# A token tower with routed experts on one core: the moments of both norms leave TensorE, outer products alternate row halves, a new order in TensorE's step, turn of y one block later

## The chip, the cores and the metric

One Trainium2 chip; the program runs on one of its cores. The metric is the device time of one execution in microseconds (us). Lower is better. Engines are called PE (TensorE), PEld (TensorE's weight loads), ACT (ScalarE), DVE (VectorE), POOL (GpSimd) and SP (SyncE).

## The reference, cut to what matters

The input x has 8 images of 64 channels and 4096 tokens. A first stage makes an embedding h of 64 features for each token, then comes a causal linear attention with 8 heads of 8 dimensions, then a layer of 8 experts of which each token takes two.

```python
h = silu(x) @ W_base.T + sigmoid(x * bases) @ W_spline.T + biases
n = (h - mean(h)) / sqrt(var(h) + 1e-5)            # over the 64 features
q, k, v = split(n @ w_qkv)                         # 8 heads of 8
for chunk in chunks:                               # 128 tokens each
    scores = (q @ k.T) * mask
    o = scores @ v + (q * q_dec) @ S
    S = blk * S + (k * k_dec).T @ v
h = h + o @ w_proj + b_proj
n = (h - mean(h)) / sqrt(var(h) + 1e-5)
gate = n @ Wg + bg                                 # 8 logits, the two highest count
out = h + sum over the two experts of softmax weight * (gelu(n @ W1 + b1) @ W2 + b2)
```

## The kernel before, in words

Everything is float32, apart from one-hot rows of the routing in bfloat16. The program has two stages with a table between them.

**Stage of the groups.** A group is one chunk of 128 tokens of four images (4 tiles of 128 tokens by 64 features), and there are 64 groups. Each engine runs its own hand-written list of `step` (lines 414, 547, 673, 897 and 1178), and a step works on seven groups at once: `f` is the newest (its x is turned into features), `v = f-1` is embedded, `u = f-2` has its moments, its q, k and v and its state, `a = f-3` has its scores and its heads, `w = f-4` its second norm and its gate, `z = f-5` its bucket, `y = f-6` is scattered to memory. The order of the work on an engine is the order of the calls in `step`; between engines there are semaphores, of which a call waits for those named at its head. `groups` peels 12 steps, then loops over 4 steps at a time in 12 turns (`Fori`), then peels the last 10.

TensorE's step before: `moments(u)` (L1033) multiplies `embed_T` and its square `square_T` with `tile_mean_sb`, 2 columns a product, which gives mean and mean square of 512 tokens. `turn_h2(w)` (L1023) turns the tokens of the second norm. `project_in(u)` (L1042 for q and k, L1046 for k and v). `gate(w)` has gate logits with the mean (L1079, 18 columns) and the mean square (L1081, 2 columns). `turn_h(u)` (L1087) turns `embed_plus_T`. Then come `scores(a)` (L1066), `embedding(v)` (L1123), `outer(u)` (L1099 for the decayed state, then L1106: 8 products of 64 rows by 64 columns, first four on the rows of sub-chunk 0, then four on those of sub-chunk 1), `rank(z)` (L1131, L1135), `heads(a)` (L1156, L1165), `carry(u)` (L1113), `project(a)` (L1173) and `count_group(z)` (L1142, L1146), which waits until DVE has read the ranks (`picked`, L888).

DVE's step: `deviations(u)` (L773 to L783, four operations on 4 columns), `decay_qk(u)` (L794, L800), `gate_spread(w)` (L839 to L845), `mask_scores(a)` (L808), `find_member(z)` (L880), `gate_experts(w)` (L851 to L874), `own_heads(u, 0)` (L821, `state_mid`), `add_attention(a)` (L830, writes `sent`), `own_heads(u, 1)` (L821, `state`), `place(z)` (L888 to L895). ACT's step: `copy_h2` with its square (L655, L656), `copy_qkv` (L623, L629), `copy_h` (L639), features, `copy_embed` with three results (L607 to L609), `copy_heads` (L647). POOL takes two powers (L523, L532) and scatters the rows (L543).

**Stage of the experts.** The rows lie in memory sorted by pair of experts; 92 blocks of 512 rows are loaded with the weights of their pair. TensorE's `block_step(k)` is `up(k)` (L1232), `down(k-1)` (L1244), `turn_x(k+1)` (L1219), `turn_y(k-1)` (L1254). ACT's is four Gelus (L706), `copy_x(k+1)` (L699) and `copy_y(k-1)` (L715). DVE's `weigh(k-1)` (L973 to L985) sums the two experts, and POOL's `store(k-1)` (L572) scatters 4 times 128 rows to the output. `SLOTS = 6` blocks of buffers stand for rows and weights, and the loop over the blocks has 6 in its body.

Of the kernel before, what the change touches and what calls it, by code (L numbers as in the profile page):

```python
# [50 lines left out]
SLOTS = 6  # L51
# [50 lines left out]
def build_tower(nc, x, front_w, front_scale, front_bias, wqk, wkv, wproj, bproj, slope_cols, slope_rows, slope_keys,  # L102
# [3 lines left out]
    with ExitStack() as ctx:  # L106
# [14 lines left out]
        embed_plus_bias = sb("embed_plus_bias", [P, 1])  # L121
        bproj_sb = sb("bproj_sb", [P, 1])
# [39 lines left out]
        embed_plus_T = sb("embed_plus_T", [P, 2 * CHUNK])  # L162
        square_T = sb("square_T", [P, 2 * CHUNK])
        minus_half = sb("minus_half", [P, TILES])
        mean_sb = sb("mean_sb", [P, TILES])
        mean2 = sb("mean2", [P, TILES])
# [18 lines left out]
        h2_square_T = sb("h2_square_T", [P, 2 * CHUNK])  # L185
        gate_sb = sb("gate_sb", [P, TILES * (EXPERTS + 2)])
# [63 lines left out]
        GATE = slice(2 * TILES, 2 * TILES + TILES * (EXPERTS + 2))  # L250
# [16 lines left out]
        moments_ready = sem("moments_ready")  # L267
        var_step = sem("var_step")
# [21 lines left out]
        h2_copied = sem("h2_copied")  # L290
        gate_ready = sem("gate_ready")
# [32 lines left out]
        VAR = 4  # L324
# [36 lines left out]
        def blocks(eng, step):  # L361
            lead = SLOTS
            loops = (BLOCKS - lead) // SLOTS - 1
            for c in range(lead):
                step(blk(c))
            with eng.Fori(0, loops) as i:
                for c in range(lead, lead + SLOTS):
                    step(blk(c, i))
            for c in range(lead + SLOTS * loops, BLOCKS + 1):
                step(blk(c))  # L370

        def two(u):
# [3 lines left out]
            (front_scale_sb, front_scale), (front_w_sb, front_w), (front_b_sb, front_bias), (ident, identity),  # L376
            (bproj_sb, bproj),
        ]
        loads = [
# [85 lines left out]
        def _(pool):  # L465
# [51 lines left out]
            def deviation(u):  # L517
                found, used = values(pool, u.count(VAR, 3), u.back(2).count(1))
                pool.wait_ge(loaded, ALL_LOADED)
                pool.wait_ge(var_step, found)  # L520
# [56 lines left out]
            def block_step(k):  # L577
                if k.back(1).exists:
                    store(k.back(1))
# [4 lines left out]
        def _(act):  # L584
# [15 lines left out]
            def copy_embed(v):  # L600
                act.wait_ge(embed_ready, v.count(1))
                if v.back(1).exists:
                    act.wait_ge(kv_ready, v.back(1).count(1))
                    act.wait_ge(h_turned, v.back(1).count(1))
                    act.wait_ge(moments_ready, v.back(1).count(1))
                ps = front_ps[:, 0, EMBED]
                sc.activation(embed_T[:, :], ps, ACT.Identity, bias=embed_bias[:, 0:1]).then_inc(embed_done, 1)  # L607
                sc.activation(square_T[:, :], ps, ACT.Square, bias=embed_bias[:, 0:1]).then_inc(embed_done, 1)
                sc.activation(embed_plus_T[:, :], ps, ACT.Identity, bias=embed_plus_bias[:, 0:1])\  # L609
                    .then_inc(embed_done, 1)  # L610

            def copy_qkv(u):

                act.wait_ge(kv_ready, u.count(1))
                act.wait_ge(var_step, u.count(VAR))
# [19 lines left out]
            def copy_h(u):  # L635
                act.wait_ge(h_turned, u.count(1))
                if u.back(2).exists:
                    act.wait_ge(h2_done, u.back(2).count(1))
                sc.activation(h[two(u)][:, :, :].rearrange("p (j i) c -> p j i c", j=2),  # L639
                              front_ps[:, 0, TURNED].rearrange("p (i j c) -> p j i c", i=2, j=2), ACT.Copy)\  # L640
                    .then_inc(h_copied, 1)

# [8 lines left out]
            def copy_h2(w):  # L651
# [4 lines left out]
                sc.activation(h2_square_T[:, :], front_ps[:, 0, TURNED], ACT.Square).then_inc(h2_copied, 1)  # L656
# [16 lines left out]
            def step(t):  # L673
                f, v, u, a, w, z, y = stages(t)
                if w.exists:
                    copy_h2(w)
                if u.exists:
                    copy_qkv(u)
                    copy_h(u)
# [50 lines left out]
        def _(dve):  # L730
# [18 lines left out]
            ve.tensor_tensor(embed_plus_bias[:, :], embed_bias[:, :], bproj_sb[:, :], ALU.add)  # L749
# [608 lines left out]
```

## Time and profile before

| | us |
|---|---|
| median of 3 runs | 2029.14 |
| lowest, highest | 2009.82, 2037.71 |
| profiled execution | 2022.64 |
| its span, first to last instruction | 2020.8 |
| busy in the span: PE, DVE, ACT, POOL | 1689.2, 800.5, 710.9, 845.7 |
| mean granted TensorE clock over the span | 0.731 of full speed |

In the rows of the trace, times are from the span's start. A row of the timeline gives start, duration, engine, line, operation, what is written and read with its shape, and how many; in brackets stands the idle time of the engine before it and what ended it. PE's and PEld's counts are of instructions, of which a float32 product has two (a transpose has one). PEclk 1.00 is 2.4 GHz and 0.50 is 1.2 GHz.

### The profile page before, as it was taken

What the parts mean: (1) busy time and instruction counts of PE and PEld (TensorE: products, weight loads), DVE (VectorE), ACT (ScalarE), POOL (GpSimd) and SP (SyncE); (2) the same over time, 40 slices, a digit from 0 to 9 for tenths busy, and PEclk for the clock granted to TensorE, in tenths of its full rate; (3) what the DMA queues carried; (4) which work ended last, traced back from release to release, by engine and by line L of the source; (5) the groups of instructions that cost most, each with busy time, mean ns of one, the idle gap of its engine ahead of it and who ended that gap; (6) DMA issues with size and microseconds to landing.
All of it is one profiled execution on the core that took longest, in us unless ns stands there. A gap on an engine that the chain in (4) does not pass through costs nothing.

```text
span 2020.8 us, 65829 instructions
## 1 busy us (share of the span) xinstructions
PE 1689.2 (84%) x25564; PEld 1235.2 (61%) x25564; DVE 800.5 (40%) x3321; ACT 710.9 (35%) x1655; POOL 845.7 (42%) x1222
## 2 busy tenths in 40 slices
PE   5999989898988988898988988997188888888886
PEld 3777767677766767677776766776044444444443
DVE  2544434443434344343334434444233343433433
ACT  3322223222323223222222223221055555555554
POOL 1233324332333333233233324333246666666666
PEclk9865566565557567555557657656599999999999
DMA  2111111111111111111111111111344333333331
GB/s 55 37 34 36 30 34 34 32 29 32 35 32 35 29 38 35 30 35 29 31 32 35 31 29 42 29 24 24 104 118 117 110 107 114 101 108 111 115 102 37
DMA packets 99971, 109.83 MB, mean 54 GB/s; under 512 B 21952, under 2 KB 71783, under 8 KB 99728
## 3 DMA queue, kind: packets, MB, share of 16 engines
q1 hardware_dynamic: 79760, 88.42, 16.1%
q0 software_dynamic: 19968, 17.66, 3.5%
q8 instruction: 215, 3.52, 0.7%
q14 instruction: 28, 0.23, 0.0%
HBM read 67.45 MB, written 25.39 MB: 46 GB/s over the span
## 4 chain that ended last, share of the span: by engine, by line
PE 82%; issue 5%; DVE 5%; ACT 4%; SPq 2%; POOL 0%; DMA 0%; ACTq 0%; DVEq 0%; POOLq 0%
PE score_ps L1232 9%; PE qkv_ps L1244 9%; PE score_ps L1066 8%; PE qkv_ps L1106 8%; PE front_ps L1123 6%; PE score_ps L1165 6%; PE score_ps L1033 4%; PE qkv_ps L1099 4%; PE qkv_ps L1042 3%; PE score_ps L1156 3%; ACT y_T L715 3%; PE front_ps L1254 3%; PE qkv_ps L1113 3%; PE front_ps L1023 3%; PE qkv_ps L1046 3%
## 5 line engine op out<-in xcount | busy, mean ns | idle before, releaser
L572 POOL DMA_INDIRECT out<-result,rows x368 | 363.1, 987 | 219.2 <-issue 137.0
L523 POOL TENSOR_TENSOR rstd<-var,minus_half 128x4 f32<-128x4 f32 x64 | 66.6, 1041 | 598.4 <-DVE var L779 598.4
L543 POOL DMA_INDIRECT scratch<-sent,dest x256 | 259.1, 1012 | 76.0 <-issue 76.0
L706 ACT ACTIVATE hidden<-score_ps,weights 128x512 f32<-128x512 f32 x368 | 223.1, 688 | 169.4 <-PE score_ps L1232 169.4
L808 DVE TENSOR_TENSOR probs<-score_ps,decay_mask 128x512 f32<-128x512 f32 x256 | 159.0, 684 | 168.6 <-PE score_ps L1066 168.6
L1232 PE MATMUL score_ps<-x_T,weights 64*128 64x256 f32 x1472 | 185.4, 391 | 2.0 <-ACT x_T L699 1.7
L973 DVE TENSOR_TENSOR weighted<-front_ps,rows 128x512 f32<-128x512 f32 x92 | 63.6, 692 | 309.7 <-PE front_ps L1254 309.7
L1106 PEld LDWEIGHTS qkv_ps<-v_pad,k_dec 64*128 64x128 f32 x1024 | 155.6, 295 | 41.6 <-issue 41.6
L830 DVE SCALAR_TENSOR_TENSOR sent<-score_ps,rstd,h 128x64 f32<-128x64 f32 x256 | 55.0, 278 | 317.7 <-PE score_ps L1173 317.7
L1066 PE MATMUL score_ps<-qk_heads 8*64 8x64 f32 x8192 | 169.2, 305 | 11.8 <-DVE gate_sb L839 4.2
L1244 PE MATMUL qkv_ps<-hidden,weights 128*64 128x512 f32 x736 | 178.2, 605 | 0.0
L1066 PEld LDWEIGHTS score_ps<-qk_heads 8*64 8x64 f32 x8192 | 147.0, 188 | 42.4 <-issue 20.3
L1106 PE MATMUL qkv_ps<-v_pad,k_dec 64*128 64x64 f32 x1024 | 166.8, 392 | 0.0
L647 ACT ACTIVATE heads_T<-score_ps 128x256 f32<-128x256 f32 x64 | 24.6, 384 | 372.3 <-PE score_ps L1165 372.3
L1232 PEld LDWEIGHTS score_ps<-x_T,weights 64*128 64x128 f32 x1472 | 136.1, 188 | 30.8 <-issue 16.2
L1254 PE MATMUL front_ps<-ident,y_T 128*128 128x128 f32 x368 | 60.4, 287 | 96.4 <-ACT y_T L715 96.4
L1123 PE MATMUL front_ps<-feat,front_w_sb 128*64 128x256 f32 x512 | 126.9, 642 | 5.8 <-ACT feat L598 4.5
L1165 PE MATMUL score_ps<-probs,v_pad 64*32 64x64 f32 x8192 | 123.0, 290 | 0.3 <-issue 0.3
L655 ACT ACTIVATE h_T<-front_ps 128x256 f32<-128x256 f32 x64 | 24.6, 384 | 273.6 <-PE front_ps L1023 273.6
L1165 PEld LDWEIGHTS score_ps<-probs,v_pad 64*32 64x32 f32 x8192 | 108.7, 135 | 7.2 <-issue 0.5
L1254 PEld LDWEIGHTS front_ps<-ident,y_T 128*128 128x128 f32 x368 | 38.6, 140 | 119.4 <-ACT y_T L715 119.4
L607 ACT ACTIVATE embed_T<-front_ps,embed_bias 128x256 f32<-128x256 f32 x64 | 30.3, 474 | 229.7 <-PE front_ps L1123 229.7
(158 smaller groups left out, 2864.9 us busy)
## 6 DMA issues: line engine op xcount, KB each, us to landing
weights<-in_bucket_weights SPq DMA_DIRECT2D x92, 388.0 KB, 3.4
xin<-in_x SPq DMA_DIRECT2D x128, 128.0 KB, 2.8
qk_heads<-qk_T SPq DMA_DIRECT2D x256, 64.0 KB
rows<-scratch SPq DMA_DIRECT2D x92, 140.0 KB, 2.1
out<-result,rows POOLq DMA_INDIRECT x368
scratch<-sent,dest POOLq DMA_INDIRECT x256
scratch<-padding_sb SPq DMA_DIRECT2D x29, 140.0 KB, 2.0
padding_sb<-in_padding SPq DMA_DIRECT2D x1, 140.0 KB, 2.2
```

Of the source, the lines that this page charges most:

```text
L543: gp.indirect_dma_start(out=scratch[:, :], out_offset=bass.IndirectOffsetOnAxis(ap=dest[two(y)][:, b:b + 1], axis=0), in_=sent[y.slot][:, ...
L572: gp.indirect_dma_start(out=out.rearrange("b t c -> (b t) c"), out_offset=bass.IndirectOffsetOnAxis(ap=ids, axis=0), in_=result[two(k)][:, ...
L706: sc.activation(hidden[two(k)][n][:, :].rearrange("p (q i t) -> p i q t", q=2, i=2), up_ps[:, 2 * (n // 2):2 * (n // 2) + 2, 2 * P * (n % ...
L808: ve.tensor_tensor(probs[r][:, :, :, :].rearrange("p b g t -> p b (g t)"), score_ps[:, r, :].rearrange("p (b k) -> p b k", b=TILES), bc(de ...
L1033: last = te.matmul(score_ps[:, 3, 4 * n + 2 * i:4 * n + 2 * i + 2], of[:, CHUNK * i:CHUNK * (i + 1)], tile_mean_sb[:, :], start=True, stop ...
L1066: last = te.matmul(score_ps[SUB * s:SUB * (s + 1), r, cols], qk_heads[two(a)][dims, 2 + g, tokens], qk_heads[two(a)][dims, g, tokens], sta ...
L1106: last = te.matmul(qkv_ps[:, s, C * b:C * (b + 1)], k_dec[two(u)][keys, b, :], v, start=s == 1 and b == 0, stop=s == 0, skip_group_check=True)
L1123: last = te.matmul(front_ps[C * j:C * (j + 1), 0, EMBED], front_w_sb[:, n, :], feat[two(v)][n][:, 2 * CHUNK * j:2 * CHUNK * (j + 1)], star ...
L1165: last = te.matmul(score_ps[at:at + 32, s, cols], v_pad[two(a)][keys, b, 4 * g + r, :], probs[r][keys, b, g, :], start=False, stop=r == 3, ...
L1232: last = te.matmul(up_ps[:, 2 * e + i, cols], weights[k.slot][part, UP_AT + P * n:UP_AT + P * (n + 1)], x_T[two(k)][part, :], start=True, ...
L1244: last = te.matmul(down_ps[C * e:C * (e + 1), :], weights[k.slot][:, at:at + C], hidden[two(k)][2 * e + half][:, :], start=half == 0, stop ...
L1254: last = te.transpose(token_ps[:, P * b:P * (b + 1)], y_T[two(k)][:, P * b:P * (b + 1)], ident[:, :])
```

## The change

1. The moments of the first norm leave TensorE. `turn_h` now turns `embed_T` itself into `score_ps` bank 3, at the start of the step; DVE takes `bn_stats` and `bn_aggr` of it (4 of each) and adds `b_proj` to it while it copies it to `h`, which ACT's `copy_h` did before. ACT's `copy_embed` writes one result in place of three.
2. The mean square of the second norm leaves TensorE. ACT takes 4 squares of 64 columns with a sum (`square_h2`), between `copy_h2` and `copy_qkv`. `gate` keeps 2 products of 4 and writes to another bank.
3. `outer` alternates the row halves: product by product, sub-chunk 0, sub-chunk 1.
4. TensorE's step has a new order, and `count_group` goes to the next step (group `y`). DVE's `gate_spread` stands ahead of `decay_qk`, and `find_member` ahead of `mask_scores`. `heads` waits for the masked scores in three parts.
5. In the stage of the experts `turn_y`, `weigh` and `store` come one block later (`k-2`), `turn_y` stands between `up` and `down`, and `SLOTS` is 8, so the loop's body has 8 blocks.

```diff
-SLOTS = 6
+SLOTS = 8
...
             def deviations(u):
-                mean, square = (score_ps[:, 3, 4 * n:4 * n + 4].rearrange("p (i j) -> p j i", i=2) for n in range(2))
...
+                by_tile = score_ps[:, 3, H].rearrange("p (i j c) -> p j i c", i=2, j=2)
+                dve.wait_ge(h_turned, u.count(1))
+                for b in range(TILES):
+                    last = ve.bn_stats(stats[:, b, :], by_tile[:, b // 2, b % 2, :])
+                last.then_inc(stats_done, 1)
...
+                ve.tensor_tensor(h[two(u)][:, :, :].rearrange("p (j i) c -> p j i c", j=2), by_tile,
+                                 bproj_sb[:, :].unsqueeze(1).unsqueeze(1).to_broadcast([P, 2, 2, C]), ALU.add)\
+                    .then_inc(h_copied, 1)
...
+                for b in range(TILES):
+                    last = ve.bn_aggr(moments[:, b, :], stats[:, b, :])
+                last.then_inc(moments_done, 1)
...
+            def square_h2(w):
+                act.wait_ge(h2_done, w.count(1))
...
+                for b in range(TILES):
+                    last = sc.activation(h2_square[:, b, :], sent[w.slot][:, b, H_AT:H_AT + C], ACT.Square,
+                                         scale=float(C) ** -0.5, accum_out=h2_mean_square[two(w)][:, b:b + 1])
+                last.then_inc(squares_done, 1)
...
             def outer(u):
-                for s in range(SUBS):
-                    if s == 0:
...
-                    for b in range(TILES):
+                for b in range(TILES):
+                    for s in range(SUBS):
...
             def heads(a):
-                pe.wait_ge(probs_done, a.count(4))
+                pe.wait_ge(probs_done, a.count(4, 2))
...
                 for r in range(4):
+                    if r >= 2:
+                        masked, = values(pe, a.count(4, r + 1))
...
+                        pe.wait_ge(probs_done, masked)
...
             def block_step(k):
                 if k.exists:
                     up(k)
+                if k.back(2).exists:
+                    turn_y(k.back(2))
                 if k.back(1).exists:
                     down(k.back(1))
                 if k.ahead(1).exists:
                     turn_x(k.ahead(1))
-                if k.back(1).exists:
-                    turn_y(k.back(1))
```

TensorE, from the last product of one step (`proj`, L1173) into the next, in the kernel before:

```order
L1173 MATMUL score_ps<-wproj_sb,heads_T 128x128 x2
L1142 MATMUL rank_ps<-member,not_before_bf 128x112
L1146 MATMUL rank_ps<-member,ones_bf 128x28 x6
L1033 MATMUL score_ps<-tile_mean_sb,embed_T 128x2 x2
L1033 MATMUL score_ps<-tile_mean_sb,square_T 128x2 x2
L1023 MATMUL front_ps<-ident,sent 64x128 x4
L1042 MATMUL qkv_ps<-embed_T,wqk_c 128x256 x2
L1046 MATMUL qkv_ps<-wkv_c,embed_T 128x128 x4
L1079 MATMUL score_ps<-wg_c,h_T 128x18
L1081 MATMUL score_ps<-tile_mean_sb,h_square_T 128x2
L1079 MATMUL score_ps<-wg_c,h_T 128x18
L1081 MATMUL score_ps<-tile_mean_sb,h_square_T 128x2
```

The same place in the changed kernel, up to the scores (L1059):

```order
L1165 MATMUL score_ps<-wproj_sb,heads_T 128x128 x2
L1078 MATMUL score_ps<-ident,embed_T 128x128 x2
L1026 MATMUL front_ps<-ident,sent 64x128 x4
L1130 MATMUL rank_ps<-member,not_before_bf 128x112
L1134 MATMUL rank_ps<-member,ones_bf 128x28 x6
L1035 MATMUL qkv_ps<-embed_T,wqk_c 128x256 x2
L1039 MATMUL qkv_ps<-wkv_c,embed_T 128x128 x4
L1069 MATMUL score_ps<-wg_c,h_T 128x18 x2
L1111 MATMUL front_ps<-feat,front_w_sb 64x256 x4
L1059 MATMUL score_ps<-qk_heads 64x64 x64
```

The turn of `embed_T` stands first and the counts (`rank_ps`) stand behind the turn of `sent`; the products of 2 columns are gone, and the embedding (L1111) stands ahead of the scores.

DVE at the start of a step, from the moments to the first mask, in the kernel before (`h_mean` and `h_var` are of the second norm, `gate_sb` holds the gate's logits):

```order
L773 COPY mean_sb<-score_ps 128x4
L775 TENSOR_TENSOR mean<-score_ps,mean_sb 128x4
L779 SCALAR_TENSOR_TENSOR var<-score_ps,mean 128x4
L783 RECIPROCAL rvar<-var 128x4
L794 TENSOR_TENSOR k_dec<-qkv_ps,k_decay 128x64x2
L800 TENSOR_TENSOR q_dec<-qkv_ps,q_decay 128x256
L794 TENSOR_TENSOR k_dec<-qkv_ps,k_decay 128x64x2
L800 TENSOR_TENSOR q_dec<-qkv_ps,q_decay 128x256
L839 COPY gate_sb<-score_ps 128x40
L841 TENSOR_TENSOR h_mean<-gate_sb 128x4
L845 SCALAR_TENSOR_TENSOR h_var<-gate_sb,h_mean 128x4
L808 TENSOR_TENSOR probs<-score_ps,decay_mask 128x512 x4
```

The same place in the changed kernel:

```order
L763 BN_STATS stats<-score_ps 128x6 x4
L767 TENSOR_TENSOR h<-score_ps,bproj_sb 128x256
L774 BN_AGGR moments<-stats 128x2 x4
L779 TENSOR_SCALAR var<-moments 128x4
L783 RECIPROCAL rvar<-var 128x4
L839 COPY gate_sb<-score_ps 128x36
L842 TENSOR_TENSOR h_mean<-gate_sb 128x4
L847 SCALAR_TENSOR_TENSOR h_var<-h_mean_square,h_mean 128x4
L794 TENSOR_TENSOR k_dec<-qkv_ps,k_decay 128x64x2
L800 TENSOR_TENSOR q_dec<-qkv_ps,q_decay 128x256
L794 TENSOR_TENSOR k_dec<-qkv_ps,k_decay 128x64x2
L800 TENSOR_TENSOR q_dec<-qkv_ps,q_decay 128x256
```

Nine new operations stand where four stood, and the three of `gate_spread` moved ahead of the four of `decay_qk`.

TensorE in the stage of the experts, one block and the start of the next, before the loop over the blocks, in the kernel before:

```order
L1232 MATMUL score_ps<-x_T,weights 128x256 x8
L1244 MATMUL qkv_ps<-hidden,weights 64x512 x4
L1219 MATMUL qkv_ps<-ident,normed 128x128 x2
L1254 MATMUL front_ps<-ident,y_T 128x128 x4
L1232 MATMUL score_ps<-x_T,weights 128x256 x8
```

And in the changed kernel:

```order
L1222 MATMUL score_ps<-x_T,weights 128x256 x8
L1244 MATMUL front_ps<-ident,y_T 128x128 x4
L1234 MATMUL qkv_ps<-hidden,weights 64x512 x4
L1209 MATMUL qkv_ps<-ident,normed 128x128 x2
L1222 MATMUL score_ps<-x_T,weights 128x256 x8
```

The turn of y (`front_ps` from `y_T`) moved from the end of a block to behind its first products, and it is now that of a block earlier; the turn of x (`normed`) is the last thing ahead of the next block's products.

## Rows read from the trace of the kernel before

**Rows 1.** The page: TensorE's granted clock in 40 equal slices of the span, in tenths

```profile
PEclk9865566565557567555557657656599999999999
```

**Rows 2.** Stretches: length, busy time of each engine, granted clock, DMA share, GB/s

```profile
39.90:1378.80 1338.90, 1194.12 (x22030) 958.57 (x22028) 556.10 (x2698) 377.32 (x1047) 447.36 (x783) 0.63 0.14 33
1465.10:2000.10 535.00, 438.59 (x2720) 234.38 (x2720) 208.30 (x449) 307.63 (x545) 350.08 (x355) 1.00 0.37 108
1013.54:1036.11 22.57, 20.99 (x356) 17.22 (x357) 8.78 (x43) 6.16 (x17) 7.45 (x13) 0.53 0.10 22
1232.88:1249.64 16.76, 14.61 (x364) 11.35 (x360) 8.90 (x45) 6.01 (x17) 7.46 (x13) 0.90 0.18 43
```

**Rows 3.** Timeline of a slow step on PE, 1013.54 to 1036.11 us

```profile
1013.54 1.01 PE L1033 MATMUL score_ps<-tile_mean_sb,embed_T 128*128 128x2 f32 x4 [3.62 <-issue]
...
1015.34 1.12 PE L1023 MATMUL front_ps<-ident,sent 128*64 128x128 f32 x8
...
1018.84 0.57 PE L1081 MATMUL score_ps<-tile_mean_sb,h_square_T 128*128 128x2 f32 x2
1019.27 0.59 PE L1079 MATMUL score_ps<-wg_c,h_T 128*128 128x18 f32 x2
...
1025.98 2.88 PE L1106 MATMUL qkv_ps<-v_pad,k_dec 64*128 64x64 f32 x16
...
1035.90 0.22 PE L1142 MATMUL rank_ps<-member,not_before_bf 128*128 128x112 bf16 x1 [1.57 <-DVE picked L888]
```

**Rows 4.** Timeline of a fast step on PE, 1232.88 to 1249.64 us

```profile
1232.88 0.59 PE L1033 MATMUL score_ps<-tile_mean_sb,embed_T 128*128 128x2 f32 x4
...
1233.85 0.66 PE L1023 MATMUL front_ps<-ident,sent 128*64 128x128 f32 x8
...
1237.39 2.24 PE L1066 MATMUL score_ps<-qk_heads 8*64 8x64 f32 x128 [0.55 <-DVE gate_sb L839]
1239.56 1.96 PE L1123 MATMUL front_ps<-feat,front_w_sb 128*64 128x256 f32 x8
1241.45 1.22 PE L1099 MATMUL qkv_ps<-state,decay_diag 128*128 128x256 f32 x2
1242.60 1.80 PE L1106 MATMUL qkv_ps<-v_pad,k_dec 64*128 64x64 f32 x16
```

**Rows 5.** Timeline of DVE in that fast step

```profile
1240.68 2.48 DVE L808 TENSOR_TENSOR probs<-score_ps,decay_mask 128x512 f32<-128x512 f32 x4 [2.95 <-PE score_ps L1066]
...
1245.16 0.42 DVE L821 TENSOR_TENSOR state_mid<-qkv_ps,same_head_sb 128x256 f32<-128x256 f32 x1
1247.99 0.86 DVE L830 SCALAR_TENSOR_TENSOR sent<-score_ps,rstd,h 128x64 f32<-128x64 f32 x4 [2.42 <-PE score_ps L1173]
```

**Rows 6.** Groups by line: busy us, mean ns of one | idle before

```profile
L1046 PE MATMUL qkv_ps<-wkv_c,embed_T 64*128 64x128 f32 x512 | 64.5, 398 | 0.0
L629 ACT ACTIVATE v_pad<-qkv_ps,rvar 128x64 f32<-128x64 f32 x256 | 67.5, 326 | 0.0
```

**Rows 7.** Who waited for whom, PE, 39.9 to 1378.8 us: total, times, longest

```profile
PE score_ps L1033 <- issue: 44.2, 11, 4.4
```

**Rows 8.** Chain that ended last, one block of the experts

```profile
1699.97 1.93 PE score_ps L1232 x16
1701.89 1.87 PE qkv_ps L1244 x8
1703.76 0.38 PE qkv_ps L1219 x2
...
1704.45 0.69 ACT y_T L715
...
1705.84 1.93 PE score_ps L1232 x16
```

**Rows 9.** Timeline of the same block: ACT's copy of x, and one scatter of POOL

```profile
1704.17 0.38 ACT L699 ACTIVATE x_T<-qkv_ps 128x256 f32<-128x256 f32 x1 [0.67 <-PE qkv_ps L1219]
...
1705.13 0.98 POOL L572 DMA_INDIRECT out<-result,rows  x1 [0.30 <-issue]
```

More of the change, by code:

```diff
@@ L184, in build_tower @@
         h2_T = sb("h2_T", [P, 2 * CHUNK])
-        h2_square_T = sb("h2_square_T", [P, 2 * CHUNK])
-        gate_sb = sb("gate_sb", [P, TILES * (EXPERTS + 2)])
+        h2_square = sb("h2_square", [P, TILES, C])
+        h2_mean_square = [sb(f"h2_mean_square{s}", [P, TILES]) for s in range(2)]
+        gate_sb = sb("gate_sb", [P, TILES, EXPERTS + 1])
         h2_mean2 = sb("h2_mean2", [P, TILES])
@@ L368, in blocks @@
                     step(blk(c, i))
-            for c in range(lead + SLOTS * loops, BLOCKS + 1):
+            for c in range(lead + SLOTS * loops, BLOCKS + 2):
                 step(blk(c))
@@ L603, in copy_embed @@
                     act.wait_ge(kv_ready, v.back(1).count(1))
[L604 to L609, printed above, removed]
+                sc.activation(embed_T[:, :], front_ps[:, 0, EMBED], ACT.Identity, bias=embed_bias[:, 0:1])\
                     .then_inc(embed_done, 1)
@@ L676, in step @@
                     copy_h2(w)
+                    square_h2(w)
                 if u.exists:
                     copy_qkv(u)
-                    copy_h(u)
                 if z.exists:
@@ L834, in gate_spread @@
             def gate_spread(w):
+                mean = gate_sb[:, :, EXPERTS]
                 dve.wait_ge(gate_ready, w.count(1))
@@ L1025, in turn_h2 @@
                 last.then_inc(h2_turned, 1)
-            def moments(u):
-                pe.wait_ge(embed_done, u.count(3))
-                if u.back(2).exists:
-                    pe.wait_ge(probs_done, u.back(2).count(4))
-                for n, of in ((0, embed_T), (1, square_T)):
-                    for i in range(2):
-                        last = te.matmul(score_ps[:, 3, 4 * n + 2 * i:4 * n + 2 * i + 2],
-                                         of[:, CHUNK * i:CHUNK * (i + 1)], tile_mean_sb[:, :], start=True, stop=True)
-                last.then_inc(moments_ready, 1)
             def project_in(u):
@@ L1186, in step @@
                 if w.exists:
-                    gate(w, u)
-                if u.exists:
-                    turn_h(u)
+                    gate(w)
+                if v.exists:
+                    embedding(v, w)
                 if a.exists:
                     scores(a, w, u)
-                if v.exists:
-                    embedding(v, u)
                 if u.exists:
@@ L1323 @@
         "wproj": on_diagonal(f["L0_attn_w_proj"]),
-        "bproj": twice(f["L0_attn_b_proj"][:, None]),
+        "bproj": rows(f["L0_attn_b_proj"]),
         "slope_cols": by_row[:, None],
```

137 lines of the change are left out of this document (63 added, 74 removed).

## The prediction

> **What bounds the kernel now.** I read the clock first. In the stage of the groups TensorE gets tenths of 5 to 7, in the stage of the experts 9 to 10 [rows 1]. Then the stretches: the 62 steps from 39.9 to 1378.8 us take 1338.9 us, with TensorE busy for 1194 of them at a mean clock of 0.63; the experts take 535.0 us at 1.00 [rows 2]. DVE, ACT and POOL are busy for less than half of the groups, so TensorE's list of work, at the clock it gets, sets the end there. Two whole steps show what the clock is worth: 22.57 us at 0.53, 16.76 us at 0.90, with the same work [rows 2]. TensorE is busy 93% of the slow one, so being busy is not what raises the clock. What a busy engine streams differs: a moment or a mean square loads a full 128 by 128 array of weights for 2 columns. Then I read one slow and one fast step instruction by instruction [rows 3, 4], DVE beside them [rows 5], what PE waits for [rows 7], and the chain of a block of the experts [rows 8, 9]. There the chain is TensorE's list and then y's copy by ACT, for which TensorE sits idle.
>
> **The change in a slow step** (clock 1.2 GHz; starts of rows, so that the pipeline's tails aren't counted). Moments: 1015.34 - 1013.54 = 1.80 us gone. Mean squares: one is 1019.27 - 1018.84 = 0.43, two 0.86 gone. Outer products: 2.88 us for 8 products [rows 3]. Their new cost has no row. L1046 alternates halves already: 256 products in 64.5 us are 0.25 each at the mean clock, for 128 columns [rows 6], where these take 0.36 for 64. So 8 alternated ones cost no more than 2.0, and no less than half of 2.88, 1.4. I take 1.7, the middle: 1.1 gone (bounds 0.9 and 1.4; nothing if the halves don't overlap at all).
>
> The Trainium skill, "TensorE: Matmul & The Clock Gate", under "Part 3: Packing small matmuls — row/col tiling", says that a weight load overlaps a running product only where the row group differs, and that products in distinct row groups run together. By it a pair costs about what one does, 1.4 for the eight, 0.3 below what I take.
>
> The wait for `picked` at the step's end is 1.57 [rows 3] and goes, as the counts stand behind two other calls now. What is late next is `sent`: DVE writes it first (0.86) and then state and picked, whose pitches are some 0.33 each, so the turn of `sent` would wait 1.57 - 0.66 = 0.9, and the turn of `embed_T` (0.6, moved, not new) covers 0.6 of it. 1.2 gone. In sum 1.80 + 0.86 + 1.1 + 1.2 = 5.0, so 22.6 becomes 17.6.
>
> **In a fast step.** In the 16.76 us the embedding (1.89) and the decayed state (1.15) still ran at 1.2 GHz [rows 4]; at 2.4 they halve, which gives 16.76 - 1.5 = 15.2 before, wholly fast. Of it go the moments (0.97), two mean squares (0.44), 40% of the outer products (0.7 of 1.73), and 1.47 of wait, in whose place stand 0.9 - 0.3 = 0.6. The scores wait 0.55 for `gate_sb` [rows 4]; the embedding stands between them and the gate now, so that goes. Together 0.97 + 0.44 + 0.7 + 0.9 + 0.55 = 3.5. A new wait comes. From the first mask to the end of `state_mid` DVE needs 1245.58 - 1240.68 = 4.9 us [rows 5], all queued behind the scores; TensorE has, between the scores and `carry`, decayed state 0.6, outer 1.0, ranks 0.3, heads 0.7 + 1.4 = 4.0. `carry` waits 0.9, and behind it the projection and the next step. So 15.2 - 3.5 + 0.9 = 12.6.
>
> **What I cost at nothing.** DVE's nine new operations: PSUM reads of 64 columns (0.28 for L830's kind, 4 in 0.86) and small ones. They run beside `turn_h2`, the counts and `project_in`. If that cover fails, they delay `decay_qk` and `outer` by 0.5 to 1 us. ACT's four squares: 0.326 is the nearest row (64 columns, L629) [rows 6], 1.3 together, beside 1.1 + 2.0 of `project_in` in a slow step and 1.1 in a fast one, and then gate, embedding and scores (3.5 fast) stand between `kv_ready` and `outer`, against 2.2 of copies. ACT gets rid of two results of the embedding and a copy, 1.3 us. No DMA is added but a wider `b_proj` at the start. The stall of 44.2 us in 11 turns of the loop [rows 7] stays: a body of four steps still has about 2750 PE instructions in place of 2850. The blocks' body grows from 360 to 480; its turn costs 0.1 now, and I leave it so.
>
> The Trainium skill, "Runtime: NRT & Kernel Launch", "Instruction fetch mechanics", gives PE room for 2048 instructions and warns that a taken branch beyond what is fetched stalls. By it 480 fits and 2750 doesn't. Were the longer body beyond it, 9 turns by 4.0 us would be 36 us.
>
> **The clock.** Here I choose. What leaves TensorE (moments, mean squares, a wait) streams next to nothing, and the outer products get denser. In the experts' stage it is idle for 18% of the time and keeps 1.00 [rows 2], with products of 256 and 512 columns. So I expect steps to stay fast once they are, except after each of the 11 stalls, which idle it for 4 us (the step right after the stall in rows 3 is at 0.53). 15 slow steps by 17.6 are 264, 47 fast by 12.6 are 592, the stalls 44: 900 in place of 1338.9, so 439 less.
>
> **Experts.** A block is 1705.84 - 1699.97 = 5.87. PE's own part is 1.93 + 1.87 + 0.38 + 0.60 for the turn of y = 4.8. y's copy has a block's time now, and its wait of 1.05 goes. What is late next is x's copy, which the turn of y hid: the turn of x (0.44) ends, ACT takes 0.38 [rows 9], two hops of 0.04, so 0.5 idle. 5.30 a block. POOL needs 4 × (0.98 + 0.30) = 5.1 [rows 9], just below. 91 × 0.57 = 52 less.
>
> **Sum.** 2022.6 (the profiled execution; its span and 1.8 around it) - 439 - 52 = 1532. It stands 0.3% under the median of the runs shown, which is within their spread, so I leave it at 1532.
>
> **Rivals.**
> A. The clock stays as mixed as now. For: it fell at most steps' ends with TensorE busy 93%, and three waits of 0.3 to 0.9 take the place of one of 1.5. Against: the experts' stage, and that nothing thin is left but the gate and the ranks. A mean step is (1338.9 - 44)/62 = 20.9 and loses 4.2, between 5.0 and 2.6; 62 × 4.2 = 260. 2022.6 - 260 - 52 = 1710.
> B. The other engines bind: halves that don't overlap (+0.7 to 1.1 a step), squares or `bn_stats` of twice their rows ahead of the copies that `outer` waits for. 62 × 1.3 = 80 more: 1610.
> C. Slower. `square_h2` stands in ACT's queue ahead of `copy_qkv`; `outer`, and all of TensorE behind it, waits for that. It hides under 2.0 + 0.9 + 1.9 + 2.2 = 7.0 of TensorE's work less 2.2 of copies in a slow step, 4.8. To end 2% over now (+41, and the 52 of the experts made up: 1.5 a step) it has to eat 5.0 + 4.8 + 1.5 = 11.3 us, 2.8 a square; at 3 us each it gives about 2110. Nine times the nearest row of 0.326, so 2 in 100.
>
> **Chances.** Forecast 0.72, A 0.18, B 0.08, C 0.02. If every step is fast and the halves overlap wholly: 62 × 12.4 + 44 = 813, that is 1445. The range goes from 1440 to 1700, which leaves out most of A and the 2 of C. Faster by over 2% (what a measurement of this kernel can tell from no change) 0.97, within 0.01, slower 0.02.
>
> **What would show it.** A granted clock near 0.9 in the groups (A: 0.65); steps of 12 to 13 us with a few of 17 to 18 behind the stalls; 8 outer products in 1.7 us at 1.2 GHz; `carry` waiting for `state_mid` by about 0.9, `turn_h2` for `sent` by 0.3 to 0.6; blocks of 5.3 us with 0.5 before `up` for x's copy. I am wrong if the clock stays, if `outer` waits for ACT or DVE, or if POOL holds the blocks above 5.3.

## The result, and the profile after

| | us |
|---|---|
| changed kernel, median of 4 runs (lowest, highest) | 1566.29 (1557.78, 1581.68) |
| kernel before, median of 4 runs beside it | 2023.39 |
| ratio, 95% interval | 0.7726, 0.7648 to 0.7804 |
| profiled execution of the changed kernel, its span | 1567.18, 1565.1 |
| mean granted clock over the span (before 0.731) | 0.869 |

It is faster by 23%, 34 us above the forecast of 1532. The ratios here and below leave out executions in the kernel's slower state, so they can differ a little from the quotient of the medians. The page's row of the granted clock, in the same 40 slices as in [rows 1]:

```profile
PEclk9999878778777796785978899659999999999998
```

Eights and nines have come among the sevens, but the groups are not at full clock. Stretches of the changed kernel, with the columns of [rows 2]: the 62 steps, the experts from the first `up` to the last, one fast step, and then a step that ends in a stall and the one behind it.

```profile
33.68:974.53 940.85, 822.76 (x21283) 645.80 (x21282) 595.04 (x3125) 349.40 (x1288) 446.53 (x783) 0.82 0.19 47
1050.58:1538.18 487.60, 437.50 (x2715) 236.04 (x2715) 207.85 (x449) 306.77 (x545) 357.89 (x350) 1.00 0.41 118
894.95:907.87 12.92, 11.76 (x345) 9.25 (x345) 9.68 (x51) 6.05 (x22) 7.28 (x13) 1.00 0.20 56
833.60:849.27 15.67, 11.52 (x346) 9.10 (x345) 11.55 (x59) 6.56 (x23) 7.44 (x13) 1.00 0.23 56
849.27:868.28 19.01, 17.51 (x344) 13.31 (x345) 7.93 (x43) 4.83 (x20) 7.44 (x13) 0.55 0.12 31
```

Of the 455.7 us by which the span is shorter, the 62 steps give 398.0 and the blocks 47.4; the head and the stretch between the stages give 16 more, and the tail takes 6 back. A mean clock of 0.82 says what part of the time ran at 1.2 GHz: (1 - 0.82) / 0.5 = 36%, or 339 us, where before it was 74% of 1338.9, or 991. I had forecast 15 slow steps of 17.6 us, 264, and a granted clock "near 0.9" where 0.82 was measured.

TensorE in the fast step, the counterpart of [rows 4]:

```profile
895.50 0.38 PE L1078 MATMUL score_ps<-ident,embed_T 128*128 128x128 f32 x2
896.61 0.66 PE L1026 MATMUL front_ps<-ident,sent 128*64 128x128 f32 x8 [0.73 <-DVE sent L830]
...
899.12 1.08 PE L1111 MATMUL front_ps<-feat,front_w_sb 128*64 128x256 f32 x8
900.14 1.92 PE L1059 MATMUL score_ps<-qk_heads 8*64 8x64 f32 x128
902.03 0.67 PE L1088 MATMUL qkv_ps<-state,decay_diag 128*128 128x256 f32 x2
902.63 1.11 PE L1095 MATMUL qkv_ps<-v_pad,k_dec 64*128 64x64 f32 x16
...
904.63 2.34 PE L1157 MATMUL score_ps<-probs,v_pad 64*32 64x64 f32 x128
907.34 0.70 PE L1101 MATMUL qkv_ps<-state_mid,decay_diag 128*128 128x256 f32 x2 [0.37 <-DVE state_mid L821]
907.87 0.61 PE L1165 MATMUL score_ps<-wproj_sb,heads_T 128*128 128x128 f32 x4
```

DVE in the same step (counterpart of [rows 5]), with the new work of the first norm:

```profile
897.51 0.62 DVE L763 BATCH_NORM_STATS2 stats<-score_ps 128x6 f32<-128x64 f32 x4
...
898.37 0.37 DVE L774 BATCH_NORM_AGGREGATE moments<-stats 128x2 f32<-128x6 f32 x4
...
902.57 2.48 DVE L808 TENSOR_TENSOR probs<-score_ps,decay_mask 128x512 f32<-128x512 f32 x4 [1.38 <-PE score_ps L1059]
...
906.87 0.41 DVE L821 TENSOR_TENSOR state_mid<-qkv_ps,same_head_sb 128x256 f32<-128x256 f32 x1
```

Two waits frame the step: at its start TensorE is idle for `sent`, near its end for `state_mid`. The second is longer than its 0.37, since `heads` (L1157) also paces itself by DVE's masks: its products take 2.34 us from 904.63 on, where they take 1.4 at this clock when nothing holds them (in the kernel before), behind masks that start at 902.57 and take 2.48. The scores wait for nothing, and the outer products take 903.67 - 902.63 = 1.04.

What TensorE waited for in the 62 steps: total, times, longest.

```profile
PE front_ps L1026 <- DVE sent L830: 37.6, 50, 0.8
PE score_ps L1078 <- issue: 32.1, 11, 3.3
PE front_ps L1026 <- issue: 17.2, 11, 2.4
PE qkv_ps L1101 <- DVE state_mid L821: 12.7, 19, 1.0
PE score_ps L1157 <- issue: 11.9, 12, 2.1
```

The wait for `picked` is gone. The loop's stall [rows 7] is now in two pieces, 32.1 + 17.2 = 49.3 us in 11 turns.

TensorE in one block of the experts, and POOL's scatters beside it:

```profile
1302.44 2.00 PE L1222 MATMUL score_ps<-x_T,weights 64*128 64x256 f32 x16 [0.55 <-ACT x_T L695]
1304.37 0.66 PE L1244 MATMUL front_ps<-ident,y_T 128*128 128x128 f32 x4
1304.96 1.94 PE L1234 MATMUL qkv_ps<-hidden,weights 128*64 128x512 f32 x8
1306.83 0.44 PE L1209 MATMUL qkv_ps<-ident,normed 128*128 128x128 f32 x2
```

```profile
1302.09 1.20 POOL L572 DMA_INDIRECT out<-result,rows  x1 [0.30 <-issue]
1303.59 0.98 POOL L572 DMA_INDIRECT out<-result,rows  x1 [0.30 <-issue]
1304.88 0.98 POOL L572 DMA_INDIRECT out<-result,rows  x1 [0.31 <-issue]
1306.17 0.98 POOL L572 DMA_INDIRECT out<-result,rows  x1 [0.30 <-issue]
1307.45 1.20 POOL L572 DMA_INDIRECT out<-result,rows  x1 [0.30 <-issue]
```

On TensorE 1.93 + 0.59 + 1.87 and 0.98 for the turn of x with the wait behind it are 5.37. (The 0.98 is that of the block before; behind the block shown the loop turns, and it is 1.08.) POOL's pitch is the same in this block, 1307.45 - 1302.09 = 5.36, and it has no pause. That doesn't say yet which of the two sets the pace. The traces of two kernels with the same code in this stage do: here 66 of the 368 scatters took over 1.1 us, in experiment 1 only 36, and there POOL waited for DVE's results in places, yet TensorE needed 487.60 us from the first `up` to the last in both. So TensorE's own chain, with ACT's copy of x in it, sets the pace of the blocks, and POOL keeps up with it but for a backlog at the end.

### The profile page after: what moved, and what is told of

It reads as the page before. It is cut to its first block and busy times, and to the rows that moved or that the text cites. A ratio compares the mean times of both kernels' runs of the same rounds, so it can differ in the third digit from the quotient of the medians.

```text
span 1565.1 us, 65067 instructions
## 1 busy us (share of the span) xinstructions
PE 1305.4 (83%) x24796; PEld 913.8 (58%) x24796; DVE 842.4 (54%) x3768; ACT 682.6 (44%) x1911; POOL 858.0 (55%) x1222
## 5 line engine op out<-in xcount | busy, mean ns | idle before, releaser
L572 POOL DMA_INDIRECT out<-result,rows x368 | 376.3, 1023 | 164.7 <-issue 164.4
L1059 PEld LDWEIGHTS score_ps<-qk_heads 8*64 8x64 f32 x8192 | 120.1, 146 | 43.9 <-issue 23.8
L1157 PE MATMUL score_ps<-probs,v_pad 64*32 64x64 f32 x8192 | 134.1, 265 | 12.3 <-issue 11.9
L1059 PE MATMUL score_ps<-qk_heads 8*64 8x64 f32 x8192 | 140.4, 252 | 4.2 <-issue 1.6
L1157 PEld LDWEIGHTS score_ps<-probs,v_pad 64*32 64x32 f32 x8192 | 113.2, 125 | 27.3 <-issue 16.1
L695 ACT ACTIVATE x_T<-qkv_ps 128x256 f32<-128x256 f32 x92 | 35.3, 384 | 150.3 <-PE qkv_ps L1209 150.3
L1095 PEld LDWEIGHTS qkv_ps<-v_pad,k_dec 64*128 64x128 f32 x1024 | 82.1, 238 | 28.5 <-issue 28.5
L1026 PE MATMUL front_ps<-ident,sent 128*64 128x128 f32 x512 | 50.8, 308 | 57.4 <-DVE sent L830 40.3
L1095 PE MATMUL qkv_ps<-v_pad,k_dec 64*128 64x64 f32 x1024 | 92.5, 333 | 0.4 <-issue 0.3
L619 ACT ACTIVATE qk_T<-qkv_ps 128x256 f32<-128x256 f32 x128 | 49.0, 383 | 90.5 <-DVE q_dec L800 36.9
L1111 PE MATMUL front_ps<-feat,front_w_sb 128*64 128x256 f32 x512 | 82.5, 450 | 4.5 <-ACT feat L598 4.5
L1234 PEld LDWEIGHTS qkv_ps<-hidden,weights 128*64 128x64 f32 x736 | 44.6, 136 | 68.1 <-issue 52.7
```

Of the source, the lines that this page charges most:

```text
L572: gp.indirect_dma_start(out=out.rearrange("b t c -> (b t) c"), out_offset=bass.IndirectOffsetOnAxis(ap=ids, axis=0), in_=result[two(k)][:, ...
L1059: last = te.matmul(score_ps[SUB * s:SUB * (s + 1), r, cols], qk_heads[two(a)][dims, 2 + g, tokens], qk_heads[two(a)][dims, g, tokens], sta ...
L1095: last = te.matmul(qkv_ps[:, s, C * b:C * (b + 1)], k_dec[two(u)][keys, b, :], v, start=s == 1 and b == 0, stop=s == 0, skip_group_check=True)
L1111: last = te.matmul(front_ps[C * j:C * (j + 1), 0, EMBED], front_w_sb[:, n, :], feat[two(v)][n][:, 2 * CHUNK * j:2 * CHUNK * (j + 1)], star ...
L1157: last = te.matmul(score_ps[at:at + 32, s, cols], v_pad[two(a)][keys, b, 4 * g + r, :], probs[r][keys, b, g, :], start=False, stop=r == 3, ...
L1234: last = te.matmul(down_ps[C * e:C * (e + 1), :], weights[k.slot][:, at:at + C], hidden[two(k)][2 * e + half][:, :], start=half == 0, stop ...
```

## The experiments

Each ratio is against the kernel before, run on the same chip, with its 95% interval. "Groups" is the time from DVE's first `sent` instruction to that of the last group, with the granted clock of that stretch: 954.7 us at 0.82 in the changed kernel, 1356.6 at 0.62 in the kernel before.

**1 and 2. No loop, so no stalls.** Both kernels with the loop over the steps written out:

```diff
-            with eng.Fori(0, loops) as i:
-                for c in range(lead, lead + PER):
-                    step(group(c, i))
...
+            for c in range(GROUPS + STAGES - 1):
+                step(group(c))
```

The changed kernel:

> The changed kernel with the stage of the groups written out, no loop over steps: the 11 turns of the loop, at each of which TensorE stands still for some 4.1 us in two pieces, are gone. Theory 1 (the stall also drops the granted clock, so that the step behind it takes 17.5 us in place of 13.1): 11 x (4.1 + 4.4) = 93 us less, about 1470, and a clock of 0.93 or more in the groups. Theory 2 (the clock is mixed for reasons inside the steps): 45 us less, about 1520, with as many slow steps as now.

1471.24 us (1467.37 to 1472.50), ratio 0.7261 (0.7207 to 0.7315); groups 861.5 at 0.90. That is 95 us less than the changed kernel, of which the stalls themselves were 49. The other half is the slow step behind each of them: by the granted clock (1 - 0.82) / 0.5 x 954.7 = 344 us of the groups ran at 1.2 GHz with the loop, (1 - 0.90) / 0.5 x 861.5 = 172 without it. The page's row:

```profile
PEclk9999989999989989997979986599999999999998
```

The kernel before:

> The kernel before with the same loop written out. Theory 1 (there the clock is held down by what a step holds, the thin products and the wait, not by the stalls): only the stalls go, 44 us less, about 1980, clock in the groups still 0.60 to 0.65. Rival (the stalls alone kept the clock down, and the changed order of the step mattered little): the clock rises above 0.8 and the time falls by 200 us or more.

1962.35 us, ratio 0.9727 (0.963 to 0.9825); groups 1299.4 at 0.63. Here it is worth 55 us (35 to 75), little more than the stalls' own 44, and the clock stayed where it was. So the stalls aren't what kept the clock down before; they cost a slow step only where the steps would otherwise be fast.

**3. The thin products put back.** The changed kernel with the two-column products of the kernel before, results not used. They are six a step, four ahead of the turn of `embed_T` and two in the gate, which the trace counts as 12 instructions (the expectation counts ten):

```diff
+                for n in range(2):
+                    for i in range(2):
+                        te.matmul(score_ps[:, 3, 2 * P + 4 * n + 2 * i:2 * P + 4 * n + 2 * i + 2],
+                                  embed_T[:, CHUNK * i:CHUNK * (i + 1)], tile_mean_sb[:, :], start=True, stop=True)
...
```

> The changed kernel with ten products of 2 columns per step put back on TensorE, eight ahead of the turn of embed_T and two in the gate (the moments and mean squares of before as far as TensorE goes; nobody reads them, nobody waits for them alone). Own time at full clock 1.4 us a step. Theory 1 (thin products also lower the clock): clock in the groups down from 0.86 to 0.75 or less, 62 x 1.4 = 87 us and some 60 to 100 more, 1710 to 1760. Rival (they cost their own time alone): 1650, clock unchanged; less than that where they fill the wait for sent.

1585.35 us, ratio 0.7819 (0.7753 to 0.7886); groups 972.4 at 0.81. Both expectations missed: 19 us, and the clock hardly moves. A fast step's start on TensorE shows why:

```profile
893.37 0.95 PE L1081 MATMUL score_ps<-tile_mean_sb,embed_T 128*128 128x2 f32 x8
894.19 0.41 PE L1084 MATMUL score_ps<-ident,embed_T 128*128 128x128 f32 x2
894.53 0.66 PE L1026 MATMUL front_ps<-ident,sent 128*64 128x128 f32 x8
```

The four take 894.19 - 893.37 = 0.82 us, and the wait of 0.73 for `sent` is gone: they stand in time that was idle anyway. Over the groups TensorE is busy for 70 us more and idle for 52 less. My reason for the clock ("streams next to nothing") has no support here: with the thin products or with an idle wait in their place, the clock is the same to 0.01. What is not shown is what these products do in the kernel before, where no such wait stands behind them; their removal alone was not tried.

**4. The outer products undone.** The changed kernel with `for s` outside `for b` in `outer` again.

> The changed kernel with the outer products back in the order of before (four on the upper row half, then four on the lower). Theory: eight take 1.54 us in place of 1.04 at full clock and 2.81 in place of 1.91 at half, 0.6 a step on the mean, 37 us, and a lower density costs some clock: 1605 to 1640. Rival (carry waits for DVE anyway, 0.37 to 0.9 us a step, so that the halves gained nothing): 1566 to 1580.

1614.50 us, ratio 0.7951 (0.7859 to 0.8043); groups 994.4 at 0.79. 48 us, as expected. The group of these products in this kernel and, below it, in the changed one:

```profile
L1095 PE MATMUL qkv_ps<-v_pad,k_dec 64*128 64x64 f32 x1024 | 132.9, 330 | 0.1
```

```profile
L1095 PE MATMUL qkv_ps<-v_pad,k_dec 64*128 64x64 f32 x1024 | 92.5, 333 | 0.4 <-issue 0.3
```

40 us of the 48 are their own. One product takes as long as before; they overlap.

**5. The counts put back to the step's end.** The changed kernel with `count_group(z)` behind `project(a)`, as before.

```diff
-                if y.exists:
-                    count_group(y)
...
+                if z.exists:
+                    count_group(z)
```

> The changed kernel with count_group back at the end of TensorE's step (group z), where it waits 1.5 us for the ranks to be read; the rest of the order stays. Theory 3, formed after the thin products turned out to cost nearly nothing (the clock hangs on the idle wait between two steps above all): the longer wait costs its own 0.8 to 0.9 us a step, 50 us, and the clock of the groups falls back to 0.65 to 0.75, 1700 to 1800 in all. Rival (the clock rose by the sum of many small things): own time and a little clock, 1610 to 1640.

1685.87 us, ratio 0.8326 (0.8271 to 0.838); groups 1071.1 at 0.78. 120 us, between the two expectations. Its longest wait in all, total, times and longest:

```profile
PE rank_ps L1130 <- DVE picked L890: 90.4, 60, 1.6
```

90 us of wait come back and the 37.6 for `sent` go, 53 net; the stall's two pieces are 68.5 in place of 49.3, and `heads` waits 10 longer. The rest, some 35 of the 116 us by which the groups are longer, is TensorE's busy time (868.1 in place of 833.2 us for the same instructions): products at a lower clock.

**6. The counts moved, alone.** The kernel before with that one call moved to the next step.

> The kernel before with count_group alone moved behind turn_h2 of the next step (group y), nothing else. The wait of 1.5 us goes. Theory 3: 62 x 1.4 = 87 us of wait, and the clock of the groups rises from 0.62 to about 0.74, which gives as much again or more: 1740 to 1850. Rival: 1935 to 1950 with the clock as it was.

1841.29 us, ratio 0.9089 (0.9032 to 0.9146); groups 1178.3 at 0.69. 182 us less, though the wait that it removes was 90. The groups here and, below them, in the kernel before:

```profile
56.69:1234.96 1178.27, 1091.38 (x22348) 881.20 (x22347) 557.19 (x2756) 370.81 (x1049) 462.39 (x808) 0.69 0.16 37
```

```profile
56.59:1413.18 1356.59, 1204.04 (x22348) 967.57 (x22347) 564.85 (x2756) 376.77 (x1049) 460.32 (x808) 0.62 0.14 33
```

The same 22348 instructions keep TensorE busy for 113 us less, which is the clock's part. Idle time falls by 66 and not by 90, since waits for the gate and for `sent` take some of its place. The time is within the 1740 to 1850 expected, the clock short of the 0.74.

**7. The outer products alternated, alone.** The kernel before with the changed kernel's `outer`.

> The kernel before with the alternated outer products alone. Eight take 1.91 in place of 2.81 us at half clock, 1.04 in place of 1.54 at full: 0.75 on the mean, 47 us, if nothing else moves: 1980. If density is what the clock wants, it rises somewhat and the time falls below 1950; if the shorter work between two idle waits counts, the clock may even fall and the time stays at 2000 to 2025.

1909.19 us, ratio 0.9414 (0.9352 to 0.9477); groups 1249.3 at 0.68. 114 us less. The group of these products here and, below it, in the kernel before:

```profile
L1104 PE MATMUL qkv_ps<-v_pad,k_dec 64*128 64x64 f32 x1024 | 106.2, 371 | 0.0
```

```profile
L1106 PE MATMUL qkv_ps<-v_pad,k_dec 64*128 64x64 f32 x1024 | 166.8, 392 | 0.0
```

They take 61 us less, part of it by the clock; the other 53 stand in lines that weren't touched, which run at a higher clock now. Over the groups TensorE's busy time falls by 114 us and its idle time doesn't (160 us, 153 before). Why alternated products are granted more clock, these traces don't show.

**8. DVE's `own_heads(u, 0)` ahead of `gate_experts(w)`**, in the changed kernel, so that `carry` needn't wait for the gate's 15 small operations.

```diff
-                if w.exists:
-                    gate_experts(w)
                 if u.exists:
                     own_heads(u, 0)
+                if w.exists:
+                    gate_experts(w)
```

> The changed kernel with own_heads(u, 0) ahead of gate_experts(w) in DVE's list, so that state_mid no longer stands behind 1.9 us of gate work. carry waited 0.4 us or more for it in the fast steps. Theory (a fast step, 12.9 to 13.1 in every variant so far, is bound by the chain scores, masks, gate_experts, state_mid, carry, project, sent): fast steps fall to 12.2 to 12.6 and the total by 15 to 35, 1530 to 1550. Rival (bound elsewhere, or gate_experts becomes late for the next step): 1560 to 1575.

1565.10 us (1549.80 to 1568.78), ratio 0.7708 (0.765 to 0.7767); groups 956.9 at 0.83. The wait for `state_mid` is gone and most of the fast steps take 12.3 to 12.6 us in place of 12.9 to 13.1, yet the total is the same. Some of the gain came back as longer `issue` waits in `heads` (19.1 in place of 11.9) and at the loop's turn (34.8 + 19.3 in place of 49.3), 12 us. For the rest the traces show only this: 28 of the 63 steps are wholly at full clock where 21 were (from one turn of `sent` to the next), but the others take 16.9 us on average in place of 16.0. What makes them longer stays open.

**9. The experts' part alone**, on the kernel before.

> The kernel before with part 5 of the change alone (turn_y, weigh and store one block later, turn_y between up and down, SLOTS 8). Theory: the two stages don't touch each other, so this part is worth what the trace of the changed kernel shows for its blocks, 47 us less over 91 blocks (5.88 to 5.36 a block) and 6 us more at the end, where POOL has a backlog: 2023 - 41 = 1982 (1972 to 1992), with the groups' stretch as before (1339 to 1357 us for the 62 steps). Rival: part of the 47 us came from the groups ending earlier or from rows being scattered in another rhythm; then the block stays above 5.5 us here and the time above 1995.

1983.17 us, ratio 0.9844 (0.9731 to 0.9957), which is 31 us less (9 to 54) where 41 were expected. The expectation of unchanged groups was missed: in the profiled execution, the longest of the four, they took 1375.6 us where the kernel before took 1356.6, with the same code, so the total alone would prove little. The stretch from the first `up` to the last is that of the changed kernel to 0.2 us and settles it:

```profile
1483.66:1971.42 487.76, 437.82 (x2715) 236.25 (x2715) 207.87 (x449) 307.19 (x545) 358.12 (x350) 1.00 0.42 118
```

**10. The turn of x ahead of `down`**, in the changed kernel, so that ACT's copy of x is hidden.

```diff
-                if k.back(1).exists:
-                    down(k.back(1))
                 if k.ahead(1).exists:
                     turn_x(k.ahead(1))
+                if k.back(1).exists:
+                    down(k.back(1))
```

> The changed kernel with turn_x between turn_y and down, so that ACT's copy of x is hidden behind the 1.9 us of down. Theory: POOL's scatters hold the block as well as TensorE's list (4 x (0.98 + 0.30) + 0.22 and one scatter of 1.20 make 5.37 us), so the block stays at 5.3 to 5.37 us and the time within 8 us of the changed kernel's 1566, while the wait for x_T (50 us) goes over into another wait of TensorE or ACT. Rival: the chain through TensorE and ACT alone holds it, and POOL has slack: TensorE's own list is 1.93 + 0.59 + 0.44 + 1.87 = 4.83, POOL's 5.1 is next, so the block falls to 5.1 and the time by 91 x 0.25 = 23 us, to 1543.

1581.39 us, ratio 0.7858 (0.7817 to 0.7899): not faster. The wait for `x_T` turned into another one,

```profile
PE front_ps L1244 <- DVE weighted L976: 62.1, 70, 1.8
```

and from the first `up` to the last it is 488.1 us, as in the changed kernel. POOL's scatters in the loop:

```profile
1307.31 1.24 POOL L572 DMA_INDIRECT out<-result,rows  x1 [0.30 <-issue]
1308.85 1.22 POOL L572 DMA_INDIRECT out<-result,rows  x1 [0.30 <-issue]
1310.37 0.98 POOL L572 DMA_INDIRECT out<-result,rows  x1 [0.30 <-issue]
1311.66 0.98 POOL L572 DMA_INDIRECT out<-result,rows  x1 [0.30 <-issue]
1312.95 1.22 POOL L572 DMA_INDIRECT out<-result,rows  x1 [0.31 <-issue]
```

5.64 us in this block: now two scatters of four take 1.2. The blocks are no longer alike. After the first two, TensorE takes 4.6 us for each of 14 blocks, its own list at last; then it is made to wait, and POOL's scatters, from the first to the last, take 500.8 us in place of the changed kernel's 495.0. So with TensorE's chain loosened POOL holds the stage, and hiding TensorE's wait buys nothing. Of the 15 us more, none is in this stage but some 6 of its tail: the groups took 969.6 us in the profiled run, with the same code there as in the changed kernel's 954.7. So two kernels can differ by 15 us in the groups with no edit that explains it, and experiments 3 and 8 have to be read with that margin.

**11. No loop and `own_heads` first together.**

> The changed kernel with its groups' loop written out AND own_heads(u, 0) ahead of gate_experts(w) on DVE. With the loop, own_heads first made fast steps 12.2 to 12.5 us in place of 12.9 to 13.1, and the total did not move. Theory: the total did not move because the steps behind the stalls got longer and more of them ran at 1.2 GHz; without stalls the 0.6 us a step are kept in most steps: 1471 - 62 x 0.55 = 1437 (1425 to 1450), groups' clock 0.90 or above. Rival: a shorter wait in one place only moves the clock's fall to other steps, whether there are stalls or not: 1471 within 8 us, and a groups' clock of 0.87 or below.

1457.97 us (1456.78 to 1460.75), ratio 0.7253 (0.7216 to 0.7289); groups 851.3 at 0.90. 13 us under experiment 1, whose ratio it can't be told from. Steps wholly at full clock take 12.4 in place of 13.1, but there are only 30 of them of 63 (29 in experiment 1). Neither expectation holds: the mean clock isn't lower, but of 0.6 us a step (37 in all) only 10 arrive; the others are lost in the steps that have a part at 1.2 GHz. (Those take 14.3 us on average here, 14.1 in experiment 1.) It has the lowest median of this study.

**12. Counts moved and outer products alternated**, on the kernel before.

> The kernel before with two parts of the change: count_group moved to the next step (alone: 182 us less, groups' clock 0.69) and outer with alternated row halves (alone: 114 us less, clock 0.68). Theory: both work through the clock and their gains add up or do a little more, since each makes the next fast step likelier: 2023 - 296 = 1727 (1690 to 1745), groups' clock 0.74 or above; what is then left to the changed kernel's 1566 is 47 of the experts and some 110 of moments, mean squares, own waits and order. Rival: the two prevent the same falls of the clock, so together they give little more than the larger one alone plus the outer products' own time of 47: 1795 or more, clock 0.71 or below.

1791.31 us, ratio 0.893 (0.884 to 0.9021); groups 1126.4 at 0.69. The rival holds: 50 us over the counts alone, about the outer products' own time. The steps have become alike, most of them 17.0 to 17.3 us at a mean clock of 0.70, and a wait that was rare before comes in nearly each of them:

```profile
PE score_ps L1066 <- DVE gate_sb L839: 25.2, 44, 0.6
PE score_ps L1066 <- DVE h_mean L841: 8.3, 14, 0.6
```

```profile
414.65 1.90 PE L1066 MATMUL score_ps<-qk_heads 8*64 8x64 f32 x128 [0.51 <-DVE gate_sb L839]
416.49 1.98 PE L1120 MATMUL front_ps<-feat,front_w_sb 128*64 128x256 f32 x8
```

The scores start at 2.4 GHz (1.90 us) and the embedding runs at 1.2 (1.98): in 52 of the 63 steps the clock falls within the scores, right behind this wait, and in 3 within the wait itself. That the wait is what brings it down was not tried by itself. In the changed kernel the embedding stands between gate and scores and the wait is gone. Of the 225 us from here to the changed kernel, 172 are in the groups: TensorE's busy time falls by 199 us and its idle time rises by 27. Of the 199, 99 are the thin products that leave; the embedding takes 42 less, the outer products 27, the decayed state 23 and the scores 15, with the same instructions at a higher clock. Which of the other edits raises it there (moments and squares off TensorE, this order, `heads` in parts) was not taken apart.

## Why the prediction was right, and where it was off

**The mechanism.** That TensorE's list at the clock it gets bounds the groups, and that the change shortens the list and raises the clock, held: 398 us came from the 62 steps, 439 forecast. The reason given for the higher clock has no support from the runs, and that the clock still came out near the forecast is in part luck.

**The slow step, 17.6.** Measured 19.01 - 1.48 = 17.53 in the step behind a stall, at 0.55 (1.48 is the stall's second piece in it). Held, with two errors that cancelled: the outer products take 1.91 at 1.2 GHz, near the upper bound of 2.0 and not the 1.7 chosen, and the 0.3 of wait for `sent` that the sum kept is hidden by the stall here.

**The pair of halves.** The outer products took 1.91 at 1.2 GHz and, at 2.4, 1.04 where the kernel before takes 1.54 in its steps at full clock: two thirds, not half. The Trainium skill, "TensorE: Matmul & The Clock Gate", "Part 3: Packing small matmuls — row/col tiling", lets a pair cost about what one does, by which the prediction estimated 1.4 for the eight; for float32 products of 64 columns this trace doesn't agree.

**The fast step, 12.6.** Measured 12.92, and 13.1 in the middle. Outer products 1.0 as forecast, and the scores' wait went. The mis-sized terms are the waits: `sent` 0.73 (0.6), and DVE's masks, which hold `heads` and then `carry` for some 1.3 (0.9): 907.34 - 904.63 = 2.71 for products that were put at 1.4. The chain behind it was sized rightly: 907.28 - 902.57 = 4.7 us from the first mask to the end of `state_mid`, forecast 4.9.

**Moments gone, 1.80 slow and 0.97 fast.** They did go, but in the changed kernel, experiment 3 shows, most of that is not a gain: without them TensorE waits for `sent`. The sum had the 0.6 in, and so came out right; but to put the products back costs 19 us of 457.

**The wait for `picked`.** Of the parts tried alone the largest: 182 us (experiment 6), or 120 if undone (5). The prediction had 0.9 to 1.2 a step for it, some 60 us, and the rest came with the clock.

**The clock, where I chose.** "Steps stay fast once they are, except after the stalls" was half right. Experiment 1 shows the stalls with their slow steps (95 us for 11). But with no stall at all only 29 of 63 steps (from one `sent` to the next) are wholly at full clock, so other falls remain, and 339 us ran at 1.2 GHz, not 264. The reason given, products of 2 columns, fails in the changed kernel (3) and is untested in the kernel before. What the runs show in its place: the clock is lower with the wait of 1.5 us at each step's seam (5: 0.78 for 0.82; 6: 0.62 for 0.69) and with outer products that aren't alternated (4: 0.79 for 0.82; 7: 0.62 for 0.68). A wait of 0.5 us ahead of the scores goes with a fall in most steps of experiment 12. What raises the clock from the 0.69 of experiment 12 to 0.82 stays open.

**At nothing.** ACT's squares took 897.60 to 898.65, 1.05 us with a readout of 0.19 behind each, and nothing waited for them. DVE's list there has eleven operations where four stood; they run from 897.51 to 899.25, beside `project_in`, the gate and the start of the embedding, and the outer products don't wait for them. Rivals B and C had no part. The two stalls' pieces together are 49, not 44: 5 more.

**Experts.** 5.37 a block, not 5.30: the wait for x's copy is 0.47 in the blocks ahead of the loop, which do take 5.29, and 0.55 within the loop. POOL was named as the sign of being wrong above 5.3, but it isn't what holds the blocks (487.60 us with 66 long scatters and with 36). It is nearer than "just below", since some scatters take 1.20 and not 0.98, and it leaves a backlog (tail 27 us, 21 before), for 41 in place of 52 (9, 10). The longer body of 480 instructions costs 0.1 at its turn, as before.

**The sum.** Off by 41 in the steps (5 of stalls, some 17 in waits, the rest clock) and 10 in the experts, less 16 in the head and between the stages, which I had left out: 35, and 1567 is what was profiled.

## What to carry to other kernels

Read what a wait costs in clock as well as in time: here a wait of 1.5 us at the end of each step was 90 us of idle time and 182 us of the kernel. Before pricing an instruction that leaves an engine, look for what that engine waits for next; thin products in front of a wait were nearly free (19 us, little above the 15 that two kernels differ by without a reason). A gain that is given back where another engine is equally full (POOL in the experts) or where the clock decides (experiment 8) shows only in the total, so time the whole kernel. Write out a loop whose turn stalls the bounding engine before polishing its body.

## What the runs showed of the hardware

- The granted clock was 0.55 and 0.53 over steps in which TensorE was busy for 92 and 93% (17.51 of 19.01 us here, 20.99 of 22.57 before), and 1.00 in the experts, where it was busy for 90% (437.50 of 487.60 us).
- Two products of 64 columns on different row halves overlap by a third, from start to start: 1.04 for eight at 2.4 GHz where 1.54 stood, 1.91 for 2.81 at 1.2 GHz (experiments 4 and 7).
- A sum taken along by ACT is an instruction of its own, here of 190 ns on average:

```profile
L650 ACT ACTIVATE h_square<-sent 128x64 f32<-128x64 f32 x256 | 61.4, 244 | 0.0
L650 ACT ACTIVATION_READ_ACCUMULATOR h_square<-sent 128x1 f32 x256 | 48.7, 190 | 0.0
```

- A scatter by POOL takes 0.98 us or about 1.20: 66 of 368 took over 1.1 us in the changed kernel, 101 in experiment 10, 3 in the kernel before, and 36 in experiment 1, whose code in this stage is that of the changed kernel. What decides between the two, no run shows.
- Four `bn_stats` of 64 columns take 0.62 us and four `bn_aggr` 0.37, where the four operations of 64 columns that write `sent` take 0.86 [rows 5].
